# Sequence layer with a quantised feed-forward: where the weights are quantised, and how many PSUM banks rotate

**Profiler page.** The page is one execution under the profiler, slowest core; times in us unless marked ns, Lnnn a source line. Parts: engine busy times, 40 slices in busy tenths (PEclk is TensorE's granted clock), DMA queues, the critical chain, the costliest instruction groups (busy, mean ns, idle before and its releaser), DMA issues.

```text
span 3813.3 us, 56533 instructions; the slowest of 8 cores (3802.0 to 3813.3 us)
## 1 busy us (share of the span) xinstructions
PE 2926.1 (77%) x21120; PEld 2104.9 (55%) x21120; DVE 2068.4 (54%) x6172; ACT 464.1 (12%) x979; POOL 19.5 (1%) x27
## 2 busy tenths in 40 slices
PE   3756766766763388888888888888888888888888
PEld 1322322322321267767676766767677676767767
DVE  0433433433433465566656666566655666566664
ACT  1212212112110101010010100101010100001000
POOL 0000000000000000000000000000000000000000
PEclk9888888887886699999999999999999999999999
DMA  7232332432323400000000000000000000000000
GB/s 111 64 74 62 83 75 64 82 75 65 82 65 103 156 7 29 18 23 18 28 19 20 21 18 29 18 23 18 18 29 18 23 18 29 18 21 20 12 23 23
DMA packets 141596, 161.74 MB, mean 42 GB/s; under 512 B 7808, under 2 KB 122496, under 8 KB 141072
## 3 DMA queue, kind: packets, MB, share of 16 engines
q1 hardware_dynamic: 103568, 109.07, 9.1%
q0 software_dynamic: 21120, 32.28, 5.6%
q10 hardware_dynamic: 16640, 16.78, 1.8%
HBM read 114.85 MB, written 67.11 MB: 48 GB/s over the span
## 4 chain that ended last, share of the span: by engine, by line
PE 51%; DVE 30%; DMA 9%; issue 4%; another core or an unknown queue 3%; SPq 1%; DVEq 1%; ACT 0%; ACTq 0%
PE pb L210 45%; PE pb L207 6%; DVE htmp8b L723 4%; DMA wstg_b<-w1T 3%; DVE htmp8b L730 3%; DMA wstg_b<-w2T 3%; DVE hq_sb L738 3%; DVE x_sb L574 2%; DVE x_sb L568 2%; DVE ob L568 2%; DVE z_sb L464 2%; DMA wstg_a<-w1T 2%; DMA wstg_a<-w2T 2%; DVE ztmp L458 2%
## 5 line engine op out<-in xcount | busy, mean ns | idle before, releaser
L210 PE MATMUL pb<-hq_sb,w2q 128*128 128x256 bf16 x7936 | 964.7, 284 | 187.2 <-DVE ob L568 172.8
L210 PE MATMUL pb<-xq_sb,w1q 128*128 128x256 bf16 x7168 | 951.6, 281 | 177.1 <-DVE x_sb L574 54.4
L210 PEld LDWEIGHTS pb<-hq_sb,w2q 128*128 128x128 bf16 x7936 | 803.9, 102 | 328.8 <-issue 205.6
L210 PEld LDWEIGHTS pb<-xq_sb,w1q 128*128 128x128 bf16 x7168 | 706.6, 100 | 327.4 <-issue 229.9
L210 PE MATMUL pb<-xb,winT_sb 128*128 128x512 bf16 x1792 | 459.2, 399 | 387.8 <-DVE c_t L389 324.8
L611 DVE SCALAR_TENSOR_TENSOR r_sb<-pb,b2q,x_sb 128x256 bf16<-128x256 f32 x256 | 123.9, 484 | 766.6 <-PE pb L207 766.5
L210 PEld LDWEIGHTS pb<-xb,winT_sb 128*128 128x128 bf16 x1792 | 180.8, 102 | 625.0 <-issue 437.6
L723 DVE TENSOR_SCALAR htmp8b<-pb,b1q 128x256 f32<-128x256 f32 x1024 | 424.6, 476 | 42.3 <-DVE hq_sb L738 35.5
L207 PE MATMUL pb<-xq_sb,w1q 128*128 128x256 bf16 x1024 | 287.2, 281 | 0.0
L730 DVE TENSOR_SCALAR htmp8b<-htmp8b 128x256 f32<-128x256 f32 x1024 | 230.6, 289 | 28.5 <-DVE htmp8b L723 1.4
L738 DVE TENSOR_SCALAR hq_sb<-htmp8b 128x256 bf16<-128x256 f32 x1024 | 230.8, 289 | 28.1 <-DVE htmp8b L730 0.9
(11 more groups left out here) (90 smaller groups left out, 1843.7 us busy)
## 6 DMA issues: line engine op xcount, KB each, us to landing
outT<-ob SPq DMA_DIRECT2D x32, 1024.0 KB, 4.5
xb<-xT POOLq DMA_DIRECT2D x16, 1024.0 KB, 15.6
r1s<-r_sb ACTq DMA_DIRECT2D x16, 1024.0 KB, 7.0
r1ld<-r1s SPq DMA_DIRECT2D x32, 512.0 KB, 4.1
wstg_a<-w1T SPq DMA_DIRECT2D x32, 256.0 KB, 2.9
wstg_b<-w1T SPq DMA_DIRECT2D x32, 256.0 KB, 2.9
wstg_a<-w2T SPq DMA_DIRECT2D x32, 256.0 KB, 2.8
wstg_b<-w2T SPq DMA_DIRECT2D x32, 256.0 KB, 2.9
```

The costliest lines, as they stand in the source:

```text
L210: E.matmul(o, l, r, **kw))
```

**Starting point.**

- time, three runs: 3878.3 us median (3811.8 to 3893.83)
- the profiled execution: 3814.9 us
- its span: 3813.3 us (cores: 3802.0 to 3813.3)
- TensorE busy with matmuls: 2926.1 us, 77%
- VectorE busy: 2068.4 us, 54%
- ScalarE busy: 464.1 us, 12%
- granted TensorE clock, mean of the cores: 0.90
- read from and written to memory, one core: 114.85 MB and 67.11 MB

**Computes.**

```python
ug = einsum('bld,ed->ble', x, W_in); u, gate = split(ug, 2)      # d_model 1024
b_t = einsum('bld,nd->bln', u, W_state)                          # d_state 128
dt_t = minimum(softplus(einsum('bld,nd->bln', u, W_dt) + b_dt), 10)
decay = clip(exp(-dt_t * rate), 0, 1)
h = d_t * h + (1 - d_t) * b_t                                    # scan over l
z = einsum('bln,dn->bld', hs, W_C) * silu(gate) + x * D
x = layernorm(x + einsum('bld,ed->ble', z, W_out))
# feed-forward, 1024 -> 4096 -> 1024; q() rounds and clips to a fixed-point grid
h = relu(q(q(x) @ q(w1).T + q(b1)))
x = layernorm(x + q(h) @ q(w2).T + q(b2))
```

**Patch.** Stage A quantises no feed-forward weights any more, and the two copies in memory (`w1qs`, `w2qs`) are gone. When stage A has ended, 16 pieces of 128x4096 float32 (2 MB each) are loaded into two large staging tiles and quantised by VectorE straight into `w1q` and `w2q`; the first matmul of stage B waits for the last. In PSUM, 6 banks rotate through `take_bank`, and 2 are kept for the layernorms' broadcasts. In stage A three loops that first issued all their groups and then their readers now alternate between them; the order on each engine stays.

```diff
-    wstg = [
-        sb("wstg_a", [128, 512], F32, "A", at=handles["sqb1"][1]),
+    wstage = [
+        sb("wstage_a", [128, HID], F32, "A", at=_wsbase),
+        sb("wstage_b", [128, HID], F32, "A", at=_wsbase + HID * 4),
...
+        def take_rbank():
+            b = 6 + rbank_rr[0] % 2
+            rbank_rr[0] += 1
+            if bank_owner[b] is not None:
+                assert bank_owner[b][0] != "__taken__"
+                wait("T", *bank_owner[b])
+            bank_owner[b] = ("__taken__", 0)
+            return b
...
         def take_bank():
-            b = bank_rr[0] % 8
+            b = bank_rr[0] % 6
...
                 z_done[t] = vv
-                emit_wq_stages(8)
...
-        emit_wq_stages(len(wq_stages))
...
-        w1_rl = dma("G", "qwr", w1q[:, :, :], w1qs[:, :, :],
-                    pre=endA + spill_done)
-        w2_rl = dma("Y", "qw2r", w2q[:, :, :], w2qs[:, :, :],
-                    pre=endA + spill_done)
+        def stage_quant(dst_ap, src_ap, ncols, si, shape4=False):
+            nonlocal first_stage
+            pre = list(endA) if first_stage else []
+            if len(wq_loads) >= 2:
+                pre.append(("vd", wq_loads[-2][1]))
+            first_stage = False
+            stg = wstage4[si] if shape4 else wstage[si]
+            qv = dma("Y", "qt%d" % si, stg[:, 0:ncols] if not shape4 else stg[:, :, :],
+                     src_ap, pre=pre)
+            wait("V", "qt%d" % si, qv)
+            sap = stg[:, :, :] if shape4 else stg[:, 0:ncols]
+            v = op("V", lambda E, s=sap: E.tensor_scalar(
+                out=s, in0=s, scalar1=64.0, scalar2=MAGIC,
+                op0=ALU.mult, op1=ALU.add), inc="vd")
+            wait("V", "vd", v, selfdep=True)
+            v = op("V", lambda E, s=sap: E.tensor_scalar(
+                out=s, in0=s, scalar1=MAGIC, scalar2=127.0,
+                op0=ALU.subtract, op1=ALU.min), inc="vd")
+            wait("V", "vd", v, selfdep=True)
+            vv = op("V", lambda E, s=sap, d=dst_ap: E.tensor_scalar(
+                out=d, in0=s, scalar1=-128.0, scalar2=1.0 / 1024.0,
+                op0=ALU.max, op1=ALU.mult), inc="vd")
+            wq_loads.append((qv, vv))
+
+        for k in range(DC):
+            stage_quant(w1q[:, k, :],
+                        w1T.rearrange("(k p) h -> p k h", p=128)[:, k, :],
+                        HID, k % 2)
+        for k4 in range(HC // 4):
+            stage_quant(w2q[:, 4 * k4:4 * k4 + 4, :],
+                        w2T.rearrange("(k p) e -> p k e", p=128)[:, 4 * k4:4 * k4 + 4, :],
+                        HID, k4 % 2, shape4=True)
...
         def emit_bcasts(rows, rows_vd, sv):
             mr, tr, vr, rr = rows
-            bmb, tv_mb = mm_group([(ones_row[:], mr[0:1, :])],
-                                  lambda b: ln_slice(b, TB),
-                                  pre_waits=[("vd", rows_vd)])
...
+            bmb = take_rbank()
+            wait("T", "vd", rows_vd)
...
-                wait("T", "qwr", w1_rl)
-                wait("T", "qw2r", w2_rl)
+                wait("T", "vd", wq_done)
```

More of the change, by code:

```diff
@@ L48, in build_nc @@
     r1s = nc.dram_tensor("r1s", [D, NTOK], BF16, kind="Internal").ap()
-    w1qs = nc.dram_tensor("w1qs", [128, DC, HID], BF16, kind="Internal").ap()
-    w2qs = nc.dram_tensor("w2qs", [128, HC, D], BF16, kind="Internal").ap()
     dbg = {}
@@ L135, in build_nc @@
     _wsbase = handles["sp_t"][1]
-    wstg = [
-        sb("wstg_a", [128, 512], F32, "A", at=handles["sqb1"][1]),
-        sb("wstg_b", [128, 512], F32, "A", at=handles["sqb2"][1]),
-    ]
-    woutq = [
-        sb("woutq_a", [128, 512], BF16, "A", at=handles["htmp8b"][1]),
-        sb("woutq_b", [128, 512], BF16, "A", at=handles["htmp8b"][1] + 2048),
-    ]
+    wstage = [
+        sb("wstage_a", [128, HID], F32, "A", at=_wsbase),
+        sb("wstage_b", [128, HID], F32, "A", at=_wsbase + HID * 4),
+    ]
+    wstage4 = [
+        sb("wstage4_a", [128, 4, D], F32, "A", at=_wsbase),
+        sb("wstage4_b", [128, 4, D], F32, "A", at=_wsbase + HID * 4),
+    ]
+    assert _wsbase + 2 * HID * 4 <= SB_TOP
+    assert _wsbase >= handles["w2q"][1] + HC * D * 2, "staging overlaps w2q"
     assert ptr["A"] <= SB_TOP and ptr["B"] <= SB_TOP
@@ L150, in build_nc @@
             "qw", "qx0", "qx1", "qx2", "qa0", "qa1", "qy0", "qy1", "qo",
-            "qt0", "qt1", "qws0", "qws1", "qwr", "qw2r", "qd",
-            "tm", "sd", "vd")}
+            "qt0", "qt1", "qd", "tm", "sd", "vd")}
         prog = {e: [] for e in ENGS}
@@ L184, in build_nc @@
         bank_rr = [0]
+        rbank_rr = [0]
+        def take_rbank():
[6 more added lines that the diff above has]
+            return b
         def take_bank():
-            b = bank_rr[0] % 8
+            b = bank_rr[0] % 6
             bank_rr[0] += 1
@@ L277, in build_nc @@
         silu_done = [None] * NTA
-        attn_groups = [None] * NTA
         z_done = [None] * NTA
@@ L290, in build_nc @@
         load_xb(2)
[L292 to L333, removed]
         for it in range(NTA + 1):
@@ L402, in build_nc @@
                     out=hb_t[:, p, :], in_=h_t[:, p, :]), inc="vd")
[L403 to L408, removed]
                 for e in range(8):
-                    gb, gtv = gate_groups[e]
+                    mlist = [(winT_sb[:, k, (8 + e) * 128:(9 + e) * 128],
+                              xb[:, xpar, k, :]) for k in range(DC)]
+                    gb, gtv = mm_group(mlist, full)
                     wait("S", "tm", gtv)
@@ L414, in build_nc @@
                     free_bank(gb, "sd", ssv)
+                xb_free_T[t] = gtv
                 silu_done[t] = ssv
@@ L419, in build_nc @@
                 parp = tp % 2
-                attn_groups[tp] = []
                 for e in range(DC):
@@ L425, in build_nc @@
                                      pre_waits=[("vd", z_done[tp])])
-                    attn_groups[tp].append((b, tv))
-                for e in range(DC):
-                    b, tv = attn_groups[tp][e]
                     wait("V", "tm", tv)
@@ L447, in build_nc @@
                     wait("V", "qd", dbgA_qs[0])
-                y_groups = []
+                wait("V", "sd", silu_done[t])
                 for e in range(DC):
@@ L452, in build_nc @@
                         full, pre_waits=[("vd", hb_vv)])
[L453 to L456, removed]
                     wait("V", "tm", tv)
@@ L483, in build_nc @@
                     dbgA_qs[0] = cnt["qd"]
-        emit_wq_stages(len(wq_stages))
         endA = [("tm", cnt["tm"]), ("vd", cnt["vd"]), ("sd", cnt["sd"]),
                 ("qa0", cnt["qa0"]), ("qa1", cnt["qa1"])]
-        spill_done = [("qws0", cnt["qws0"]), ("qws1", cnt["qws1"])]
-        w1_rl = dma("G", "qwr", w1q[:, :, :], w1qs[:, :, :],
-                    pre=endA + spill_done)
-        w2_rl = dma("Y", "qw2r", w2q[:, :, :], w2qs[:, :, :],
-                    pre=endA + spill_done)
+        wq_loads = []
+        first_stage = True
+        def stage_quant(dst_ap, src_ap, ncols, si, shape4=False):
[29 more added lines that the diff above has]
+                        HID, k4 % 2, shape4=True)
+        wq_done = wq_loads[-1][1]
         r1_load = [None] * NTB
@@ L504, in load_r1 @@
             if tb < 3:
-                pre += endA
+                pre += endA + [("vd", wq_loads[-1][1])]
             if tb >= 2:
@@ L512, in build_nc @@
         load_r1(1)
-        wait("V", "qws0", cnt["qws0"])
-        wait("V", "qws1", cnt["qws1"])
-        prev_htmp_v = [cnt["vd"]]
+        prev_htmp_v = [wq_loads[-1][1]]
         prev_htmp_s = [0]
@@ L555, in emit_bcasts @@
             mr, tr, vr, rr = rows
-            bmb, tv_mb = mm_group([(ones_row[:], mr[0:1, :])],
-                                  lambda b: ln_slice(b, TB),
-                                  pre_waits=[("vd", rows_vd)])
-            brs, tv_rs = mm_group([(ones_row[:], rr[0:1, :])],
-                                  lambda b: ln_slice(b, TB),
-                                  pre_waits=[("sd", sv)])
+            bmb = take_rbank()
+            wait("T", "vd", rows_vd)
+            op("T", lambda E, b=bmb, mr=mr: E.matmul(
+                ln_slice(b, TB), ones_row[:], mr[0:1, :], start=True, stop=True),
+                inc="tm")
+            brs = take_rbank()
+            wait("T", "sd", sv)
+            tv_rs = op("T", lambda E, b=brs, rr=rr: E.matmul(
+                ln_slice(b, TB), ones_row[:], rr[0:1, :], start=True, stop=True),
+                inc="tm")
             return bmb, brs, tv_rs
```

**Predicted.** The prediction took TensorE to become the bound of stage A and summed 3813 - 365 + 115 - 40 = 3523 us, stated as 3530 us. Its range was 3460 to 3630 us, eight times in ten.

**Outcome.** Change in run time: -10.1%.

| | before | after |
|---|---|---|
| median of all runs | 3822.38 us (10 runs, 3810.89 to 3932.6) | 3454.15 us (9 runs, 3421.71 to 3619.81) |
| span of the profiled execution | 3813.3 us | 3427.3 us |
| mean granted TensorE clock of the cores | 0.90 | 0.93 |

The time after is 0.8989 of the time before, 95% interval 0.8955 to 0.9023.

The account below looks back on a forecast made before the run.

Parts of the forecast that it names:

- The main cause: Stage A: without the quantising pieces fifteen periods save 22.6 us each and the last about 25, 365 us in all.
- TensorE would become the bound of stage A: Stage A: 216 matmuls need 46.6 us a tile, 48.5 us with small bank waits, against 71.1 us before.
- The stretch between the stages: Between the stages: the 59.86 us reload goes, quantising takes 175 us in its place, a loss of 115 us.
- at 427 ns for 512 columns a pass is 3.4 us: Between the stages: VectorE makes three passes over 16 pieces of 4096 columns, 164 us.
- a first load and small waits: Between the stages: added to the 164 us of passes to give 175 us, if 2 MB loads keep up.
- Stage B: Stage B: 85 us gained from a wait that goes, 45 us lost to refill, net gain 40 us.
- the wait alone: Stage B: second matmul's first group no longer waits 2.66 us for the layernorm's subtraction pass; times 32, 85 us.
- fewer groups of the first matmul being ready for VectorE: Stage B: only four hidden groups instead of six can be ready; 1 to 2 us refill a tile, 45 us.
- The slower case: Stage A saves only 100 us, transition loses 260, six banks cost 96: about 4070 us; slower by over 2%: 0.02.

**Why the prediction missed on the size and held on the direction.**

**The main cause: VectorE no longer stands in stage A waiting for weight loads.** Its instructions run in order, and before the change it went through eight pieces between two token tiles, with about 3.3 us of waiting for each one's load and 1.3 us of passes; behind them stood `c_t`, the pass that computes the input of the scan and frees a PSUM bank, and TensorE waited 22 us a tile for that bank. Without the pieces a tile takes 48.0 us instead of 70.8 and stage A is 363.5 us shorter. It is the wait for loads and neither the passes nor the traffic: with the passes kept and the loads left out a tile took 47.2 us; with all loads and stores kept and VectorE's part left out, 46.8 us; with only the banks changed and the quantising left in place, 74.7 us. The prediction had this term and its mechanism right: 365 us forecast.

**TensorE would become the bound of stage A: right.** Estimated 48.5 us a tile, measured 48.0 us, with 46.6 us of matmuls. The granted clock rose from 0.84 to 0.99, since the 22 us pauses were gone.

**The stretch between the stages: forecast 115 us longer, measured 89.** One step that failed is "at 427 ns for 512 columns a pass is 3.4 us". It scaled the whole duration by the columns, the fixed part too. A pass over 4096 columns took 2.31 us: from 512 to 4096 columns the time grew by (2310 - 427)/3584 = 0.53 ns a column, which leaves about 0.16 us of the 427 ns fixed. A third width fits: 256 float32 columns took 289 ns, so from 256 to 512 a column adds 0.54 ns. The Trainium skill, "VectorE: DVE Perf Modes", in the section on the TRN2 errata, says that operations reading SBUF run slower than their specification by a fixed cost per instruction and not by a factor; this trace agrees that a part is fixed, by the three durations, and doesn't show how much of it is extra. So the 48 passes took 109 us instead of the 164 forecast. The waits erred the other way: the prediction let VectorE's passes set the pace and added 11 us for a first load and small waits; measured, each of the two staging tiles was loaded in 8 to 10 us and then passed over for 7.1 us, a round of 16.5 us for two pieces, and VectorE stood for 40 of the 149 us instead of 11. One error of 55 us and one of 29 partly cancelled: that the term was only 26 us off is in part luck.

**Stage B: forecast 40 us shorter, measured 111.5. This is the larger miss, and the step that put the time outside the range.** The mechanism was right: the first group of the second matmul waited 2.79 us for the layernorm's subtraction pass (the pass itself took 2.66), and waits no more. Both prices set against each other were wrong. The gain was priced as the wait alone, although the first group behind the wait took 5.52 us where the ones after it took 3.55: TensorE's granted clock had fallen to half in a pause of 6 us. With a pause of about 2 us it stays at 1.00 in two tiles of three, and the group's mean fell from 5.65 to 4.12 us, 1.5 us a tile more. On the other side, 1 to 2 us a tile, 45 us, was set for fewer groups of the first matmul being ready for VectorE. Four instead of six are indeed ready, and TensorE comes out of a longer pause there at half clock (8.2 us a tile instead of 3.1). Yet that part grew by 0.34 us only: VectorE takes 3.84 us for four groups and TensorE 3.5 at full clock, so that TensorE catches up. That last step is read from the rates, and no run tries it. Over 29 tiles the wait gave 77 us, the faster group 44, and the longer part took 10: 111 us. With the one wait for the subtraction pass put back and the new banks kept, stage B took 2535.3 us instead of 2419.3, and 2529.8 with all 8 banks in rotation; so the wait and the clock behind it are the whole gain.

**The sum.** -365 + 115 - 40 = -290 us was forecast, -363.5 + 89.0 - 111.5 = -386.0 us measured. The 96 us between them are 26 from between the stages and 71.5 from stage B, less 1.5 in stage A. The undisturbed time after, near 3427 us, lies below the range of 3460 to 3630 us. The slower case that was named needed a stage A that saves only 100 us, loads at a third of the rate and banks that cost 3 us a tile; none of the three came.

**What to carry to other kernels.**

Work slipped into an in-order engine to use its idle time costs what it waits for, not what it computes: before placing loads and passes there, read how long the engine waits at their first instruction, and who waits behind it. When a pause on TensorE goes, price the matmuls behind it at the higher clock if their row is longer than that of their neighbours, and look where the slow stretch goes: here it moved to a place where another engine set the pace. Price a buffer that gets smaller from the two engines' rates, not by feel. Banks held through a long reader can be worth a rotation of their own, since in a shared one an unrelated group waits for them; here that gave 110 us in stage B and cost 21 us in stage A.

**What the runs showed of the hardware that was not expected.**

- TensorE's time at half clock in stage B hardly changed (9.9 and 9.4 us a tile) while 3.85 us a tile were gained: it moved from the start of the second matmul to the start of the first.
- Pauses of equal length had unequal results: after 1.93 us of pause TensorE went on at a granted clock of 1.00 (group 3.54 us), after 1.95 us at 0.66 on average (5.21 us), in the same kernel and place. What tells the two apart wasn't tried.
- One VectorE pass over 4096 float32 columns took 2.31 us, eight of 512 columns 3.4 us.
- Stage A bore the weight traffic at a DMA share of 0.47 without a slower tile (46.8 us).
